# Moving the halves of the queries' low part and the residual statistics within VectorE's step

## The edit

DVE makes the first half of the queries' low part (which waits for ACT's high part) at the head of its step, ahead of the values and the residual, and the second half behind the sixth maximum. Both were behind the second and the third maximum. The residual statistics go from behind the sixth maximum to the end of the step.

```diff
                 if exists(i, 2):
                     aggregate(i + 2, par)
+                if exists(i, 1):
+                    queries_low(i + 1, slot(r, 1), 0)
                 if exists(i, -4):
                     dve.wait_ge(xres_ready, i - 3)
                     dve.wait_ge(op_done, i - 3)
...
                 for u in range(UNITS):
                     if exists(i, 0):
                         maxima(i, par, u)
-                    if u in (1, 2) and exists(i, 1):
-                        queries_low(i + 1, slot(r, 1), u - 1)
                     if u == 3 and exists(i, 2):
                         inputs_low(i + 2)
-                    if u == 5 and exists(i, -4):
-                        residual_statistics(i - 4, r)
+                    if u == 5 and exists(i, 1):
+                        queries_low(i + 1, slot(r, 1), 1)
                 if exists(i, -2):
                     reciprocal_sums(i - 2, par, halved(r, turn, -2))
                 if exists(i, 2) and r % 2 == 0:
                     keys_low(halved(r, turn, 2), ((r + 2) // 2) % 2, halved(r, turn, 0))
+                if exists(i, -4):
+                    residual_statistics(i - 4, r)
```

## What the kernel has to compute

```python
q = split_heads(layernorm(x) @ Wq + bq)
k = split_heads(ctx @ Wk + bk)
v = split_heads(ctx @ Wv + bv)
P = softmax(q @ k.T / sqrt(16))
x = x + tanh(g_xattn) * (merge(P @ v) @ Wo + bo)
x = x + tanh(g_ffn) * quant_linear(relu(quant_linear(layernorm(x), w1, b1)), w2, b2)
```

## The kernel as it stood

| what | value |
|---|---|
| time, median of 3 | 1362.76 us (1360.53 to 1364.48) |
| profiled execution | 1359.13 us, span 1357.3 us |
| busy PE / DVE / ACT / POOL | 1229.9 / 1079.2 / 1053.1 / 659.0 us |
| DVE maxima (L1022) | 512, mean 654 ns |
| DVE queries' low part (L994) | 256, mean 483 ns, 123.7 us in all |
| DVE keys' low part (L1006), from 200 to 900 us | 50, mean 463 ns |
| granted clock of PE, 60 to 1000 us | 0.98 |

### One profiled run, no edit

How to read it: one execution, slowest core, us unless ns; L and a number is a source line. 1 busy time by engine, 2 the same in 40 slices (tenths; PEclk the granted TensorE clock), 3 DMA queues, 4 the chain that set the end, 5 groups by cost and what they waited for, 6 DMA issues and landing times.

```text
span 1357.3 us, 31402 instructions
## 1 busy us (share of the span) xinstructions
PE 1229.9 (91%) x9594; PEld 931.8 (69%) x9640; DVE 1079.2 (80%) x2203; ACT 1053.1 (78%) x1742; POOL 659.0 (49%) x724
## 2 busy tenths in 40 slices
PE   2879999999999999999999999983688888999998
PEld 2668787878788878888888888862344435666665
DVE  2787878787878887888788788873599997888887
ACT  4768888888888888888888888872666646787775
POOL 6334554455445554555455545431988832233332
PEclk9989999999999999999999999996799999999999
DMA  3223333333333333343333333422333312454444
GB/s 99 73 86 99 110 109 112 97 106 110 111 97 105 108 111 97 103 112 108 101 101 110 112 102 101 124 71 87 114 119 108 108 47 63 152 158 136 158 140 155
DMA packets 155145, 146.60 MB, mean 108 GB/s; under 512 B 41952, under 2 KB 142560, under 8 KB 155104
## 3 DMA queue, kind: packets, MB, share of 16 engines
q1 hardware_dynamic: 155104, 146.08, 36.0%
HBM read 78.39 MB, written 34.60 MB: 83 GB/s over the span
## 4 chain that ended last, share of the span: by engine, by line
PE 49%; DVE 30%; issue 12%; ACT 5%; POOL 2%; DVEq 1%; DMA 1%; ACTq 0%; SPq 0%; POOLq 0%
PE psum L906 11%; DVE m_neg L1022 10%; DVE q_pair L994 8%; PE psum L935 8%; PE psum L721 6%; PE psum L842 5%; DVE acc_max L1133 5%; PE psum L723 5%; PE psum L722 5%; PE psum L800 4%; PE psum L827 3%; DVE xres L1040 2%; PE psum L828 2%; ACT k_hi_n L572 1%; DVE v_one L1016 1%
## 5 line engine op out<-in xcount | busy, mean ns | idle before, releaser
L1022 DVE TENSOR_REDUCE m_neg<-psum 128x4 f32<-128x480 f32 x512 | 324.2, 654 | 52.7 <-PE psum L800 47.1
L594 ACT ACTIVATE probs<-psum 120x512 f32<-120x512 f32 x512 | 296.7, 593 | 66.5 <-PE psum L828 54.2
L827 PE MATMUL psum<-q_pair,kh_hi 128*120 128x256 f32 x1024 | 282.0, 297 | 2.4 <-ACT probs L594 1.1
L906 PE MATMUL psum<-xqT,w1q 128*128 (+1 forms) x978 | 248.6, 382 | 26.7 <-DVE acc_max L1133 18.3
L828 PE MATMUL psum<-q_max,kh_lo 80*120 80x256 f32 x1024 | 268.4, 284 | 0.0
L800 PE MATMUL psum<-kh_hi,q_pair 128*128 128x480 f32 x512 | 203.9, 399 | 26.4 <-DVE m_neg L1022 25.9
L709 ACT ACTIVATE h_i<-psum,hid_bias,hid_scale 128x512 int16<-128x512 f32 x256 | 178.5, 780 | 55.0 <-PE psum L906 45.2
L827 PEld LDWEIGHTS psum<-q_pair,kh_hi 128*120 128x120 f32 x1024 | 188.5, 184 | 44.0 <-issue 25.3
L828 PEld LDWEIGHTS psum<-q_max,kh_lo 80*120 80x120 f32 x1024 | 187.9, 183 | 9.4
L906 PEld LDWEIGHTS psum<-xqT,w1q 128*128 128x128 bf16 x1024 | 92.0, 98 | 130.1 <-DVE acc_max L1133 28.7
L1133 DVE TENSOR_REDUCE acc_max<-psum 128x1024 f32 (+1 forms) x128 | 151.0, 1222 | 23.3 <-PE psum L906 18.1
(11 more groups left out here) (149 smaller groups left out, 2703.1 us busy)
## 6 DMA issues: line engine op xcount, KB each, us to landing
x_t<-x_dram SPq DMA_DIRECT2D x64, 512.0 KB, 4.1
x_t<-in_x SPq DMA_DIRECT2D x64, 256.0 KB, 2.7
r_rows<-r_dram SPq DMA_DIRECT2D x128, 128.0 KB
x_dram<-xres SPq DMA_DIRECT2D x64, 256.0 KB, 2.2
out<-y_t SPq DMA_DIRECT2D x32, 512.0 KB, 3.2
kh_hi<-k_hi_n SPq DMA_DIRECT2D x256, 60.0 KB, 2.2
od<-od SPq DMA_DIRECT2D x64, 128.0 KB, 2.0
ctx_t<-in_ctx SPq DMA_DIRECT2D x32, 240.0 KB, 4.8
```

Of the source, the lines that this page charges most:

```text
L594: act.activation(probs[0:KEYS, c, hl:hl + 2], bank[B_ST[p % 2]][0:KEYS].rearrange("k (e s) -> k e s", e=2), ACT.Exp, scale=SCALE).then_inc ...
L827: pe.matmul(dst, kh_hi[:, r // 2, h, j, r % 2, c], q_pair[:, r, c, h], start=True, stop=False)
L906: last = pe.matmul(bank[banks + i], w1q[:, c, f * P:(f + 1) * P], xqT[:, c, bass.ds(g * GROUP, GROUP)], start=(c == 0), stop=(c == CH - 1))
L1022: dve.tensor_reduce(m_neg[:, par, t, h:h + 4], bank[B_S[u % 2]][:, 0:HH * KEYS].rearrange("p (h k) -> p h k", h=HH), AX.X, ALU.max, negate ...
```

## Expected

No engine was taken to bound an attention step alone: DVE and PE hand it back and forth. Step changes near zero over 32 pairs plus 5 us for the store gave 1368 us, range 1353 to 1386.

## Measured

Change in run time: +2.2%.

The kernel with the change takes 1392.44 us (median of 4, 1390.48 to 1393.98) against 1363.55 us (median of 4), a ratio of 1.0225, 95% interval 1.0206 to 1.0245. The profiled execution took 1393.98 us, span 1392.2 us.

A forecast was written before the change was run, and what follows sets the result against it.

The forecast's parts named there:

- The direction: Whole kernel: slower, 1368 us; chances 0.48 slower, 0.30 within 0.3%, 0.22 faster.
- the head's lateness at its source: Head of DVE's step: addition, residual and first maximum about 1.6 us late; PE's third score unit slips 0.6 us.
- TensorE's slip is given back: Attention step: DVE about 0.35 us early by the fourth maximum; PE regains its later wait for a maximum, 0.3 to 0.45 us.
- a step without a key projection: Attention loop: this kind of step, where ACT is done sooner against DVE, becomes 0.1 to 0.2 us shorter.
- A step with a key projection: Attention loop: this kind of step becomes 0.2 us longer.
- one steady pair times 32: Attention loop: step changes near zero over 32 pairs; the store's 0.15 us per pair makes 5 us.
- The store's price: SP's queue: store ahead of reciprocals' write and eight key copies, slip about 2 us; 0 to 0.8 us per pair.
- The cap on the gain: Attention loop: PE's waits for maxima, only 25.9 us in all, limit what can be won.
- The case named for a time no slower: DVE's 0.35 to 0.7 us lead at the fourth maximum shortens most steps, queue's slip stays in slack: about 1352 us.

## Afterwards

### Why the prediction was wrong

The kernel became 28.9 us slower, 1392.44 against 1363.55. The main cause: the first half of the queries' low part, at the head of VectorE's (DVE's) step (the head half), waits for ScalarE's (ACT's) high part, and the values, the residual and the first maximum wait behind it. In a kernel with the other two moves kept, and with the residual's store made to wait for the residual alone and no longer for the moved statistics (the freed store, below), the first half at the head makes the difference between 1344.51 and 1388.59 us, 44.1 us on the same chip. Alone, with nothing else moved, it took the kernel from 1360.24 to 1397.09 us. With the first half three operations later, behind the residual and still ahead of the first maximum, VectorE's wait for the high part fell from 82.3 to 5.8 us, and a pair of neighbouring steps took 27.47 us, as with the first half back in its old place (27.48). In both the store still waited for the statistics, which could hide a smaller cost of the place itself.

- **The direction, and the head's lateness at its source.** The prediction was slower, 1368 us, with the first maximum late because ScalarE's high part lands after the head's idle time ends. That held: VectorE waited 82.3 us for it in the whole span (0.8 before), and the third score unit of TensorE (PE) came 0.70 us later in its step, for a forecast 0.6.
- **The step that failed: that TensorE's slip is given back.** The forecast had VectorE 0.35 us early by the fourth maximum, up to 0.7 where the gain was hoped for, and TensorE getting back its later wait for a maximum, 0.3 to 0.45 us, so that a step without a key projection would be 0.1 to 0.2 us shorter. VectorE was 0.34 us early with a key projection and 0.74 without, as forecast, but TensorE got next to nothing back: its wait moved from the sixth unit to the third, and over the span its waits for maxima stayed at 24.9 us against 25.9. The step without a key projection grew, from 13.14 to 13.44 us in the two timelines (13.12 to 13.45 on average in the steady loop). The late third unit also makes TensorE transpose the inputs late, which the forecast did not follow; in that step ScalarE's rounding of them came 0.40 us later, its sixth exponential 0.38 us, the eighth score unit 0.28 us. VectorE's lead was spent waiting, 0.41 us for ScalarE and 0.27 us for TensorE. A step with a key projection, forecast 0.2 us longer, took 14.37 us in place of 14.09. So a pair cost 0.59 us (27.86 against 27.27), not near zero; over the 28 pairs of the steady loop that is 16.5 us.
- **A term that was left out: the ends of the loop.** The sum was one steady pair times 32. Of the 34.9 us between the two profiled executions (spans of 1392.2 and 1357.3 us) 18 lie elsewhere. What stands ahead of the fifth step gave 8.4 us: the fifth step opens, with ScalarE's copy of the maxima's rows, at 113.9 to 114.4 us in the three kernels with the first half at the head and at 104.0 to 107.3 in the four with it in its old place. TensorE's granted clock in that stretch was 0.88 in the three and 0.90 to 0.94 in the four, and no run separates its part. The last three steps gave 5.4 us. In the first of them ScalarE once stood 4.68 us for the normalised output, as the reciprocals' write had gone right behind the load of the second weights; that wait was 4.03 to 5.92 us in each kernel whose store waited for the late statistics and at most 0.63 us in the others. The rest, 4.6 us behind the loop (456.9 against 452.4), is not shown to come from the change: that stretch, mostly the unchanged feed-forward block, takes 453.4 to 456.9 us in the six kernels of the experiments, whichever part of the change they have.
- **The store's price: the size near only by luck, and one of its two carriers unnamed.** The forecast was 5 us, by way of a queue that slips by about 2 us and eight key copies that land late. The slip came (the copies begin 2.1 us later in their step), but its price was hidden behind the head half: with the head half in place, freeing the store took the time from 1392.44 to 1388.59 us, or from 28.9 to 27.1 us above the kernel before of its own runs, which is not clear of the noise. Without the head half it gave 26.5 us (1371.02 to 1344.51), and the statistics moved alone cost 21.2 us. The key copies did carry it: with the statistics moved alone their issue and landing take 12% of the span in the chain that ended last, and TensorE waited for them 25 times. ScalarE's wait for the normalised output, which the prediction did not name, grew too, from 17.8 to 56.2 us. What each of the two is worth is open.
- **The cap on the gain held.** TensorE's waits for maxima, 25.9 us, were named as the most that could be won. With the first half in its old place and the store freed, so that neither cost was paid, they fell to 7.5 us, 18.4 less, and the kernel gained 17.0 us (1361.47 to 1344.51). The case named for a time no slower, about 1352 us from VectorE's lead with the queue's slip in slack, did not come: the lead was there and was spent. The gain that was found is that of another kernel, without the head half.

Not run: the kernel before with the store freed and nothing else, and the second half moved alone. So how much of the 17.0 us belongs to which edit is open. The timeline of the kernel before argues that the freed store has little of it: in one of two neighbouring steps the store is issued at 511.30 us and the next write of the queue only at 514.24, and in the other the store stands directly behind the eight key copies, so it does not hold the queue in either.

### What to carry to other kernels

An idle hole in an engine's program belongs to a wait: before work is moved into it, ask when that work's own input lands, since an engine that works in order makes everything behind the moved work wait too. Follow a slip across engines, through every buffer that the late engine fills next, before counting a lead on one engine as a gain. And look for what an operation releases, not only for how long it takes: 0.75 us of statistics held a store, the store held a queue, and waiting for the producer of the data alone gave 26.5 us back where no larger delay hid it. Last, test a cause with the others taken away as well: behind the head half the same edit seemed to give almost nothing.

### What the runs showed of the hardware

Two delays of one loop did not add. Over 56 steps VectorE's wait for ScalarE at the head of the step cost 35.0 us, the store held back by the statistics 24.7 us, and both together 35.3 us.

A small write landed late behind a large load. The reciprocals' write of 16 KB lands 1.9 us after its issue in the median of the kernel after; in the stretch where the 1024 KB load of weights was issued just ahead of it, it took 4.9 us. With the statistics moved alone the same neighbours gave 5.1 us. In the kernel before, where the write was issued 2.7 us after the load, it took 3.1 us. From the view of transfers for 893 to 904 us of the kernel after (KB each, us to landing):

```profile
w_raw<-in_L_ffn_w SPq DMA_DIRECT2D x1, 1024.0 KB, 6.1
...
r_dram<-rden_c SPq DMA_DIRECT2D x1, 16.0 KB, 4.9
```

The Trainium skill, "DMA: Bandwidth & Descriptors", section "Latency and other measured facts", gives the latency of the device memory as 0.2 us on average and 2 us at high load, and calls it the main part of a transfer's fixed cost. The trace agrees in the direction, 3.0 us more behind the load (1.9 to 4.9), but that is the whole time to landing: whether the memory or the transfers ahead of the write made it, no run here separates.
